# A floor under 16 sums of squares: VectorE tensor_scalar in place of a two-element reduce

### What is the reference?

```python
def _layer(x, wqkv, qs, ksc, wo, lg, lb, w1, b1, w2, b2):
    h = shift_token(x)
    q, k, v = jnp.split(h @ wqkv, 3, axis=-1)
    q, k, v = (to_heads(q), to_heads(k), to_heads(v))     # 8 heads of 64
    q = l2norm(q) * qs                                    # t / clip(norm(t), 1e-12)
    k = l2norm(k) * ksc
    q, k = rotary_xpos(q, k)
    o = local_attention(q, k, v)
    x = x + o @ wo
    h = layer_norm(shift_token(x)) * lg + lb
    a, g = jnp.split(h @ w1 + b1, 2, axis=-1)
    return x + (a * gelu(g)) @ w2 + b2

x = layernorm(x + self_attention(x))
x = layernorm(x + cross_attention(x, ctx))
for l in range(2):
    x = _layer(x, ...)
x = layernorm(x + (x_after_layers))
```

### What was edited?

The floored sum is no longer a reduce over pairs (sum, 1e-24) but a `tensor_scalar` that takes the maximum of each sum and an immediate 1e-24. The tile of the sums is half as large and without gaps, the two memsets that wrote the constants are gone, and so is VectorE's wait on its own memsets before the loop.

```diff
-            s.ss = sb(f"{n}_ss", [128, 2 * LH, 2])
+            s.ss = sb(f"{n}_ss", [128, 2 * LH])
...
-        PREP_V_FIXED = 8
-        PREP_V_LOCAL = 14
-        PREP_V_BIAS = 22
+        PREP_V_FIXED = 6
+        PREP_V_LOCAL = 12
+        PREP_V_BIAS = 20
...
                 nc.vector.memset(s.xT[64:128, 0:1], 0.0).then_inc(prep_v, 1)
-                nc.vector.memset(s.ss[:, :, 1:2], 1e-24).then_inc(prep_v, 1)
...
-                dve.wait_ge(prep_v, PREP_V_FIXED)
...
-                    nc.vector.tensor_reduce(s.ss[:, LH * a:LH * a + LH, 0:1], s.sq[:, a, :, :], AX.X, ALU.add)\
+                    nc.vector.tensor_reduce(s.ss[:, LH * a:LH * a + LH], s.sq[:, a, :, :], AX.X, ALU.add)\
                         .then_inc(s.square_sum, 4)
                     dve.wait_ge(s.square_sum, v + 8 * a + 4)
-                    nc.vector.tensor_reduce(s.sc[:, LH * a:LH * a + LH], s.ss[:, LH * a:LH * a + LH, :], AX.X, ALU.max)\
+                    nc.vector.tensor_scalar(s.sc[:, LH * a:LH * a + LH], s.ss[:, LH * a:LH * a + LH], 1e-24, None, ALU.max)\
                         .then_inc(s.square_sum, 4)
```

### Where does the old version spend its time?

How to read it: one execution, slowest core, us unless ns; L and a number is a source line. 1 busy time by engine, 2 the same in 40 slices (tenths; PEclk the granted TensorE clock), 3 DMA queues, 4 the chain that set the end, 5 groups by cost and what they waited for, 6 DMA issues and landing times. The chain is left out here.

```text
span 1422.9 us, 39538 instructions
## 1 busy us (share of the span) xinstructions
PE 1321.8 (93%) x12472; PEld 925.6 (65%) x12472; DVE 1074.4 (76%) x3190; ACT 978.9 (69%) x2694; POOL 762.6 (54%) x843
## 2 busy tenths in 40 slices
PE   6889999999999999999999999999999999998964
PEld 3456666766666666766666776666676766666653
DVE  2567888877888887788888877888887788888542
ACT  2257767777777777777776777776777777776553
POOL 1035555555566565556556555556565565556442
PEclk9799999999999999999999999999999999999775
DMA  5000000000000000000000000000000000000000
GB/s 162 11 6 4 5 8 6 6 4 6 4 4 6 6 6 4 6 4 4 6 6 6 6 4 4 3 5 6 6 6 4 6 4 4 6 5 4 3 3 4
DMA packets 22219, 12.55 MB, mean 9 GB/s; under 512 B 5878, under 2 KB 21024, under 8 KB 22176
## 3 DMA queue, kind: packets, MB, share of 16 engines
q1 hardware_dynamic: 21600, 10.96, 2.6%
q10 hardware_dynamic: 576, 1.05, 0.2%
HBM read 9.91 MB, written 2.10 MB: 8 GB/s over the span
## 5 line engine op out<-in xcount | busy, mean ns | idle before, releaser
L1192 POOL TENSOR_TENSOR local_rn<-local_sc,half_neg 128x8 f32<-128x8 f32 x128 | 210.2, 1649 | 161.7 <-DVE local_sc L1040 161.3
L855 ACT ACTIVATE local_e<-local_ps,local_bias,local_rn 128x128 f32<-128x128 f32 x512 | 236.5, 495 | 41.0 <-DVE local_bias L1053 41.0
L1213 POOL TENSOR_TENSOR local_e<-local_e,local_rd 128x512 f32<-128x512 f32 x128 | 133.0, 1039 | 138.4 <-DVE local_rd L1057 138.4
L589 PE MATMUL self_ps<-self_z,self_e 128*128 128x129 f32 x1024 | 151.3, 289 | 5.9 <-ACT self_e L782 2.6
L609 PE MATMUL local_ps<-wz,self_kT 128*128 128x512 f32 x256 | 144.2, 646 | 1.8 <-ACT self_kT L788 1.0
L589 PEld LDWEIGHTS self_ps<-self_z,self_e 128*128 128x128 f32 x1024 | 129.8, 193 | 21.1 <-issue 11.5
L974 DVE SCALAR_TENSOR_TENSOR self_y<-self_ps,self_rd,self_y 128x128 f32<-128x128 f32 x448 | 133.2, 345 | 6.7
L805 ACT ACTIVATE self_z<-local_ps 128x512 f32<-128x512 f32 x128 | 76.8, 600 | 81.9 <-PE local_ps L609 81.9
L855 ACT ACTIVATION_READ_ACCUMULATOR local_e<-local_ps,local_bias,local_rn 128x1 f32 x512 | 124.5, 243 | 0.0
L1048 DVE TENSOR_REDUCE local_m<-local_ps 128x4 f32<-128x512 f32 x128 | 87.8, 686 | 43.5 <-PE local_ps L512 43.5
L835 ACT ACTIVATE local_sq<-local_ps 128x512 f32<-128x512 f32 x128 | 76.5, 598 | 47.1 <-PE local_ps L668 46.2
(11 more groups left out here) (172 smaller groups left out, 3385.6 us busy)
## 6 DMA issues: line engine op xcount, KB each, us to landing
self_xin<-x SPq DMA_DIRECT2D x32, 64.0 KB, 1.7
cross_cin<-ctx_in SPq DMA_DIRECT2D x32, 64.0 KB, 1.8
out<-local_out SPq DMA_DIRECT2D x32, 64.0 KB, 1.6
wqkv_s<-wqkv SPq DMA_DIRECT2D x2, 768.0 KB
wz<-w_heads ACTq DMA_DIRECT2D x4, 256.0 KB, 6.1
w_r<-w SPq DMA_DIRECT2D x2, 341.0 KB
con<-consts SPq DMA_DIRECT2D x1, 640.0 KB, 6.2
wo_s<-wo SPq DMA_DIRECT2D x2, 256.0 KB
```

The lines of the kernel that those rows point to most:

```text
L589: last = nc.tensor.matmul(bank[:, 129 * j:129 * j + 129], s.e[:, h0 + j, :], s.z[:, h0 + j, :], start=True, stop=True)
L855: nc.scalar.activation(s.e[:, a, p, :], bank[:, 128 * p:128 * p + 128], ACT.Exp, bias=s.bias[:, a, p:p + 1], scale=s.rq[:, a, p:p + 1], ac ...
L1192: nc.gpsimd.tensor_tensor(s.rn[:, heads], s.sc[:, heads], half_neg[:, 0:LH], ALU.pow).then_inc(done, STEP)
L1213: nc.gpsimd.tensor_tensor(s.e[:, a, :, :], s.e[:, a, :, :], s.rd[:, a, :].unsqueeze(2).to_broadcast([128, LH // 2, 128]), ALU.mult)\
```

### What were the times without the change?

| quantity | before |
|---|---|
| median of 3 runs | 1421.72 us (1420.57 to 1424.68) |
| the profiled execution | 1424.68 us, span 1422.9 us |
| TensorE matmul busy | 1321.8 us (93%) |
| VectorE busy | 1074.4 us (76%) |
| ScalarE busy | 978.9 us (69%) |
| GpSimd busy | 762.6 us (54%) |
| mean granted TensorE clock | 0.967 |
| L1040, the reduce for the floor, 128x8 from 128x16 | x128, 21.7 us, 170 ns each |
| L1078, a scalar operation 128x1 | x64, 9.8 us, 154 ns each |
| TensorE busy per 200 us, 300 to 1300 us | 193.2 us |

### What was predicted before the run?

TensorE was taken to bound the loop, busy 39.7 of about 41.1 us, with one short stop set by VectorE's gate. A GpSimd wait of 32 x 0.5 = 16 us gave 1437 us, range 1421 to 1452 us; slower 72%.

### Did it help?

Change in run time: +1.0%.

The changed kernel took 1435.14 us (median, 1433.28 to 1436.38) against 1421.14 us (1414.71 to 1424.68) for the kernel before beside it: ratio 1.0101, 95% interval 1.0078 to 1.0124, slower by 14 us.

The account below looks back on a forecast made before the run.

Parts of the forecast that it names:

- The prediction's rival: At the scalar operation: eight elements take no lock or slip in ahead of GpSimd's product; 1420 us, no change (within 0.3%: 20%).
- direct gain: 128 small reduces become scalar operations, 154 ns against 170 ns each: at most 2 us saved, most of it off the path.
- The path: VectorE from rotary products to gate, nearly gapless: a delay there passes to TensorE's weight load of the MLP output product.
- The size of the delay: Scalar operation behind GpSimd's product holds VectorE until about 728.15; next rotary product and gate about 0.5 us late per sample.
- Counting one delay only: Later scalar operations come after the GpSimd work they would have met, so the delay counts once per sample: 32 x 0.5 = 16 us.

### Why was the prediction right, and where its size was off?

The prediction: slower, 1437 us. Measured: 1435.14 us, 14 us slower.

**The main cause.** A `tensor_scalar` of 128x8 f32 with source and destination in SBUF waits on VectorE until the GpSimd instruction that is already running has ended; the two-element `tensor_reduce` that it replaced did not. In layer 0's keys it starts 0.08 to 0.09 us after a GpSimd product of 1.04 us and takes 0.98 us instead of 0.17 us, for 28 of the 32 samples (for the four others, while the pipeline fills and empties, it takes 0.65 to 0.87 us), and the loop goes from 41.12 to 41.49 us. What shows it: the same scalar operation on padded tiles took 1422.3 us (ratio 0.9998, 0.9987 to 1.0009) where its source was 3 rows of 4 and its destination 12 in a row, and 1435.3 us (1.0092, 1.0065 to 1.0120) with 4 rows and 16. In the first every floor took 165 to 168 ns, also the 98 of 128 that began while GpSimd was busy; in the second up to 994 ns. The Trainium skill (VectorE: DVE Perf Modes, "What auto-detection actually checks") says that a single-source operation goes through two ports if source and destination lie in SBUF and their outermost dimensions (of those longer than 1) are both even, or equal; the runs agree, with 3 against 12 sparing the wait and 4 against 16 or 8 against 8 bringing it; 3 against 12 is the only pair tried that the rule exempts. It also says (SBUF — State Buffer, "Who interferes with whom") that such an operation and a GpSimd one exclude each other for a whole instruction and that a reduce never takes part; the ends agree: each of the 68 floors that began during a GpSimd instruction ended 0.02 to 0.04 us behind it, the long one at 730.11 behind 730.08. The reduces of before agree too: 97 of the 128 began during a GpSimd instruction, and none took more than 172 ns.

The prediction's rival was that eight elements take no such wait, or that the operation slips in ahead of the GpSimd product. Neither came about: eight elements waited, and the floor began behind the product in every steady iteration.

**The instruction itself.** The prediction took at most 2 us of direct gain, sized by a 128x1 scalar operation of 154 ns. Where it does not wait, the 128x8 form of the change takes 171 ns at least, against 169 to 172 ns for the reduce. With the waits taken away by padding, the scalar form took 166 ns and the kernel ran in the time of before. Nothing was to be gained.

**The path.** The prediction had the delay pass from the floor over the rotary product and the gate to TensorE's weight load of the MLP output. This was right: that wait rose from 21.4 to 32.7 us, 0.35 us per sample, and the loop grew by 0.37 us. With the wait padded away the weight load waited 21.5 us, in a run with the scalar operation at all four places.

**The size of the delay** was the term that was off: 0.5 us per sample forecast, 0.37 us measured. The floor became 0.81 us longer (0.98 - 0.17). Of this, 0.35 us was time in which VectorE had waited for ScalarE's squares anyway. Another 0.09 us is the overlap with the next instruction, which starts before the recorded end of its forerunner: the floor ended at 730.11, the next product had started at 730.02. What is left is 0.81 - 0.35 - 0.09 = 0.37 us. The prediction let the next product begin behind GpSimd's end (0.5 us later than before), and so missed the overlap. The forecast took 0.5 us 32 times, 16 us; 0.37 us 32 times would be 11.8 us. The medians moved by 14 us, with an interval of 11 to 18 us, so the total came closer than the term, and that is luck. Only 26 iterations run at the steady pace, and they lost 9.5 us. The prediction did not look at the filling and emptying of the pipeline: between the two padded kernels, of 3 rows and of 4, these lost 2.5 us on top of 9.2 us in the steady iterations. What is left of the 14 us, some 2 us, is not traced and lies within the interval.

**Counting one delay only.** The prediction said that the first delay moves the later floors out of the way of GpSimd's work. Right but for a small rest, and shown from both sides. With the scalar operation in layer 0's keys alone, the loop took 41.49 us, as with all four. With the three others alone it took 41.48 us: layer 1's keys then started 0.71 us after GpSimd's query sum, took 0.58 us, and held up the maxima of the self attention, on which TensorE waited (the transpose of the maxima: 12.5 us, against 1.2 us before). In the changed kernel that floor came 1.07 us after the start of the same sum; it still took 0.23 us instead of 0.17 us, and the next instruction came 0.15 us after it instead of 0.13 us.

**The set-up.** Two memsets and one wait on them less made no difference that a run shows: with two memsets and the wait in place, the kernel of 4 padded rows took 1435.30 us, against 1435.14 us for the change.

### What carries over to other kernels?

Before a small VectorE reduce is turned into a scalar operation, look at what GpSimd does at its start: it may wait for the rest of GpSimd's instruction, and that counts for more than the 0.17 us of its own. If the operation must stay, a source and destination whose first dimensions differ, one of them odd, took the wait away here with four elements of padding. Price such a stall by the start of the next instruction on the same engine, less the idle time that stood there before, and don't add up stalls of one iteration without looking whether the first one moves the next out of the way.

### What did the runs show of the hardware that was not expected?

- The wait for GpSimd comes however small the work is: 8 elements per partition, 0.17 us of work, waited 0.81 us, and a source stride of two elements made no difference (978 ns median over 32).
- Padding from 8 to 12 elements made the scalar operation no longer (166 ns against 171 ns for the quickest of 8); from 3 rows to 4 it went from 165 to 174 ns at least. At this size the form that waits for GpSimd brought no speed for its wait.
- Consecutive VectorE instructions overlap in the records even behind a stalled one: the next began 0.09 us before the recorded end (730.02 against 730.11).
